# Layer 0 of a two-layer graph network: exchanged operands in the permuting matmuls, half of the low one-hots on VectorE, ranks in two items, parts of 57 to 94 tiles

## The chip, the cores and the metric

The kernel runs on one core of a Trainium2 chip. The metric is the device time of the whole program in microseconds (us); less is better. A core has five engines with an instruction queue each, taken in order: TensorE (PE), VectorE (DVE), ScalarE (ACT), GpSimd (POOL) and SyncE (SP, which only issues transfers here). Engines wait for each other by semaphores.

## The reference

A graph of 3125 nodes and 53125 edges, sorted by target `dst`; every node and every edge has 128 numbers. Layer 0 sums the rows of the targets for each source, layer 1 is an attention over the edges. Cut to what matters here:

```python
def _L0_gnn_ref(x, edge_index, W, b):            # row = src, col = dst
    agg = segment_sum(x[col], row, num_segments=n)
    deg = segment_sum(ones, row, num_segments=n)
    h = concatenate([x, agg / (deg[:, None] + 1e-06)], axis=1)
    return relu(h @ W + b)

# in _L1_gnn_ref
loop_sum = segment_sum(edge_attr, dst, num_segments=n)
cnt = segment_sum(ones, dst, num_segments=n)
...                                              # attention over the edges, softmax per dst
x = layernorm(x + L0(x));  x = layernorm(x + L1(x))
```

The edges come sorted by `dst`, but `agg` sums by `src`. So layer 0 sorts the edges by source on the chip, gathers the rows `x[dst]` in that order, and sums them. Beside that it makes `loop_sum` for layer 1, for which the order is right already.

## The kernel before

The nodes are 25 buckets of 128 (`NT`), the edges 425 tiles of 125 (`T`, `TE`). `layer0` (line 292) sorts the edges in five **parts** of 45, 86, 98, 98 and 98 tiles (`Plan.sizes`, line 173). A part goes through these steps:

- **rank**: the 25 buckets are taken in chunks of five (three chunks in part 0). For a chunk `mark_buckets` (602) writes a 0/1 matrix on DVE; on PE `count_chunk` (895) sums it and `sum_chunk` (905) ranks within the tile; on DVE `scan_chunk` (612) runs a scan over the counts and `place_chunk` (627) adds the two and takes a maximum per tile. `split_places` (639) turns the result, a place for each edge, into a high and a low number (`high_f`, `low_f`), and then releases ACT (`place_ready`).
- **perm**: for each group of four tiles a one-hot of the low number (`low`, 128 columns) and one of the high number (`high`, `T2` columns: 44, 84, 96, 96, 96) are made, one of them times the edge's value. `make_high` (656) makes `high` on DVE. `make_low` (501) makes `low` on ACT with two activations a tile (L510, L517); for the groups that `by_vector` (198) names (every second, third or fourth) DVE makes `low` too (L669) and a product (L673). `permute` (915) multiplies them on PE into `ps_v`, which puts every edge in its place. An fp32 matmul here is two passes, each with a weight load (PEld) of its own. Three buffers (`LB`) lie between makers and PE.
- **decode** (675): DVE reads `ps_v`, and its lower 12 bits, `row_idx`, release POOL to gather the part's rows (L483, one transfer for 128 rows, 416 in all, into a ring of 16 groups of four). The upper bits go over PE (`turn_sources`, 960) and ACT (L551) to `pick_sources` (967).
- **pairs**: 134 windows (`Q`) of four 128-row blocks. `make_onehot_s` (739) on DVE, `sum_src` (1000) on PE into the one bank `ps_g` (the last three alternate with `ps_a`, `sum_bank`, 422), `add_src` (733) on DVE into `src_sum`. POOL may run 16 groups ahead of the pairs (line 480).

The stream for `loop_sum` runs between: 113 windows **attr**, with four transfers each issued by SP (L454, four buffers, `AB`), one-hots from ACT (`make_onehot`, 490), `sum_attr` (986) on PE and `add_attr` (727) on DVE. It can start after "tiles", "upto", "pick", "nodes" and "slots" (lines 832 to 868, 1074 to 1084) have made its tables.

What sets the order is a list written by `Plan.steps` (226): steps 0 to 109, each with some pair, attr, rank and perm items and single ones (count, turn, loc, decode). PE, DVE and ACT all walk the same list and do their share of each item, in order. DVE adds the sum of a pair or attr at the beginning of the item that follows it (`add_last`, 782). In a rank item `r` of eight, DVE scans chunk `r-1`, marks `r+1` and places `r-3`; PE sums `r-2`, then counts `r`.

```python
            def sum_chunk(p, c):
                ...
                if p:
                    pe.wait_ge(chunk_placed, plan.chunk0[p] + c)
```

So PE's sum of a chunk waits until DVE has placed the chunk before it. After layer 0 come `nodes`, `attend` and `finish`, which the change leaves alone.

Of the kernel before, what the change touches and what calls it, by code (L numbers as in the profile page):

```python
# [25 lines left out]
BF16 = mybir.dt.bfloat16  # L26
# [6 lines left out]
P = 128  # L33
BANK = 512
U = 4
# [133 lines left out]
class Plan:  # L169


    def __init__(self, g):
        self.sizes = (45, 86, 98, 98, 98)
# [24 lines left out]
    def by_vector(self, n):  # L198

        p, i = self.groups[n]  # L200
        return i % (2, 3, 4, 4, 4)[p] == 0
# [24 lines left out]
    def steps(self, NB):  # L226
# [3 lines left out]
        prep = {11: "tiles", 12: "upto", 13: "pick", 14: "nodes", 15: "slots", 86: "edges", 87: "firsts", 89: "ends 0",  # L230
                91: "ends 1", 93: "flags", 95: "split"}
        once = {(0, 0): ("count", 0), (1, 0): ("turn", 0), (2, 0): ("loc", 0)}
        rank_at = (None, 0, 11, 31, 54)
        rank_to = (None, 1, 14, 34, 57)
        perm_at = (None, 2, 15, 35, 58)
        perm_to = (None, 9, 28, 51, 74)
        for p in range(1, NP):
            once[max(perm_at[p], 4), p] = ("count", p)
            once[perm_to[p] + 1, p] = ("turn", p)
            once[perm_to[p] + 2, p] = ("loc", p)  # L240
# [7 lines left out]
        while pairs <= self.Q or attr <= NB:  # L248
# [5 lines left out]
            pairs_due += 1.45 if j >= 8 else 0.0  # L254
# [7 lines left out]
            attr_due += 0.0 if j < 17 else 1.15 if j < 75 else 1.6  # L262
# [25 lines left out]
PART, T2MAX, NT_LAG = 98, 96, 24  # L288
# [3 lines left out]
def layer0(nc, g, m, a):  # L292
# [4 lines left out]
    AB, OB, LB = 4, 4, 3  # L297
# [7 lines left out]
    with ExitStack() as ctx:  # L305
# [9 lines left out]
        src_i = sb("src_i", [CR, CC, TE], I32)  # L315
        dst_i = sb("dst_i", [CR, CC, TE], I32)
# [12 lines left out]
        upto = m.attr_sum[:].rearrange("p n w -> p (n w)")[0:CR, 0:CC * K].rearrange("r (c k) -> r c k", c=CC)  # L329
# [3 lines left out]
        summed_c = spare[0:TE, NT * PART + 50:NT * PART + 50 + BANK]  # L333
# [21 lines left out]
        src2_i = sb("src2_i", [P, T2MAX], I32)  # L355
        src2_f = sb("src2_f", [P, T2MAX])
# [13 lines left out]
        rows = sb("gathered", [P, RING_G * U, P + 1])  # L370
# [12 lines left out]
        COUNT_BANKS = [ps_p, half_g[0], half_g[1]]  # L383
        SUM_BANKS = [ps_c, half_a[0], half_a[1]]

        src_in, dst_in, loaded, weights_in, preset = sem("src_in"), sem("dst_in"), sem("loaded"), sem("weights_in"), sem("preset")
# [11 lines left out]
        src2_ready, src2_turned, src2_copied, loc_found, loc_ready = (  # L398
# [23 lines left out]
        def sum_bank(q):  # L422

            return ps_a if q >= Q - U and q % 2 else ps_g
# [1539 lines left out]
```

## Time and profile before

| | us |
|---|---|
| median of 3 runs | 1469.17 (1469.03 to 1477.22) |
| the profiled execution: its own time | 1472.82 |
| its span, first instruction to last | 1471.0 |
| PE / DVE / ACT / POOL busy | 1106.2 / 1074.9 / 888.7 / 896.0 |
| mean granted TensorE clock | 0.903 |

The page's first part gives busy times. As matmuls are pipelined and their ends are modelled, a busy PE is not a PE at its peak. The second part cuts the span in 40 slices, the fifth groups instructions by line. Where an instruction waited, a row says how long its engine sat idle and what released it: `[4.34 <-DVE row_idx L681]`. A granted clock of 1.00 stands for 2.4 GHz, 0.50 for 1.2 GHz.

### The profile page before, as it was taken

To read this page: it belongs to the slowest core of one execution; us is meant where nothing else is said; L and a number is where in the kernel's file an instruction comes from. 1 tells how busy PE (TensorE), PEld (TensorE's weight loads), DVE (VectorE), ACT (ScalarE), POOL (GpSimd) and SP (SyncE) were. 2 spreads that over 40 slices of the span, in tenths; PEclk is the share of its full clock that TensorE was granted. 3 is DMA by queue.
4 is the path that set the end of the run, shared out by engine and by line. 5 is a ranking of instruction groups with operands and counts; after the bars stand their busy time and mean duration, and the time that the engine had idled before them with its cause. 6 is when DMAs were issued, how large, how long until landed. Compare 5 with 4: busy or idle time off the path is not lost. (4 is left out here: it accounts for less than half of the span.)

```text
span 1471.0 us, 29934 instructions
## 1 busy us (share of the span) xinstructions
PE 1106.2 (75%) x8067; PEld 988.3 (67%) x8067; DVE 1074.9 (73%) x2140; ACT 888.7 (60%) x2481; POOL 896.0 (61%) x896
## 2 busy tenths in 40 slices
PE   6396587669856987867897898887888788788860
PEld 5294477558745876766665787776877787777740
DVE  6755676667666755675556788898888898888866
ACT  5190299439944997573245865666666666666515
POOL 0756464675667567772006677777777777777404
PEclk9996589869977999999898999999899999999975
DMA  2111122323332334443111333333333333333101
GB/s 64 44 36 43 54 81 78 91 78 94 102 89 81 96 101 129 131 130 94 43 43 50 110 98 97 97 102 101 93 96 100 99 100 103 98 99 98 35 1 44
DMA packets 154726, 122.13 MB, mean 83 GB/s; under 512 B 19931, under 2 KB 139960, under 8 KB 154568
## 3 DMA queue, kind: packets, MB, share of 16 engines
q1 hardware_dynamic: 126888, 63.47, 15.3%
q0 software_dynamic: 27680, 56.74, 14.0%
q8 instruction: 75, 1.23, 0.3%
q14 instruction: 83, 0.68, 0.2%
HBM read 116.90 MB, written 3.24 MB: 82 GB/s over the span
## 5 line engine op out<-in xcount | busy, mean ns | idle before, releaser
L483 POOL DMA_INDIRECT gathered<-in_x,row_idx x416 | 417.2, 1003 | 254.7 <-issue 121.3
L1426 POOL DMA_INDIRECT xl<-xl_rows,src_idx x429 | 437.1, 1019 | 144.0 <-issue 128.3
L1704 PE MATMUL ps_cs<-w_e,attr_t 128*125 128x128 f32 x904 | 183.5, 286 | 0.0
L1705 PE MATMUL ps_cs<-src_sum,onehot_ct 128*125 x904 | 183.1, 286 | 0.0
L737 DVE TENSOR_TENSOR src_sum<-src_sum,ps_g 128x516 f32 x132 | 91.1, 690 | 109.3 <-PE ps_g L1010 102.1
L1010 PE MATMUL ps_g<-gathered,onehot_s 128*128 x1056 | 162.4, 303 | 0.2 <-DVE onehot_s L744 0.2
L929 PE MATMUL ps_w<-high,low 125*128 125x96 f32 (+2 forms) x850 | 136.5, 321 | 33.5 <-ACT low L517 21.7
L929 PEld LDWEIGHTS ps_w<-high,low 125*128 125x128 f32 x850 | 128.5, 235 | 39.0 <-ACT low L517 26.5
L1010 PEld LDWEIGHTS ps_g<-gathered,onehot_s 128*128 128x128 f32 x1056 | 149.0, 217 | 6.3 <-issue 1.1
L494 ACT ACTIVATE apart<-column,dst_lo 125x128 f32<-125x128 f32 x452 | 143.8, 389 | 6.4
L1439 ACT ACTIVATE apart<-column,dst_lo 125x128 f32<-125x128 f32 x452 | 144.2, 395 | 5.2 <-PEq L1131 5.2
L1704 PEld LDWEIGHTS ps_cs<-w_e,attr_t 128*125 128x125 f32 x904 | 145.5, 202 | 0.0
L1705 PEld LDWEIGHTS ps_cs<-src_sum,onehot_ct 128*125 128x125 f32 x904 | 144.5, 201 | 0.0
L1450 ACT COPY attr_t<-ps_ce 128x500 f32<-128x500 f32 x113 | 65.0, 575 | 126.5 <-PE ps_ce L1666 126.4
L510 ACT ACTIVATE apart_l<-column,low_f 125x128 f32<-125x128 f32 x293 | 93.1, 388 | 68.7 <-DVEq L652 64.8
L1731 PE MATMUL ps_m<-message,onehot_c 125*128 125x136 f32 x904 | 128.8, 286 | 0.0
L731 DVE TENSOR_TENSOR attr_sum<-attr_sum,ps_a 128x516 f32 x92 | 63.7, 692 | 83.7 <-PE ps_a L996 80.9
L517 ACT ACTIVATE low<-apart_l,value,minus_value 125x128 f32<-125x128 f32 x293 | 120.8, 482 | 6.5 <-PE ps_w L929 4.2
L1731 PEld LDWEIGHTS ps_m<-message,onehot_c 125*128 125x128 f32 x904 | 115.6, 193 | 5.5
L499 ACT ACTIVATE onehot<-apart 125x512 f32<-125x512 f32 x113 | 71.2, 630 | 77.3 <-PE ps_a L996 58.0
L1666 PE MATMUL ps_ce<-ident,attr_c 125*128 125x125 f32 x452 | 73.2, 287 | 54.6 <-issue 46.7
L996 PE MATMUL ps_a<-attr,onehot 125*128 125x129 f32 x736 | 104.1, 287 | 0.0
(318 smaller groups left out, 2279.8 us busy)
## 6 DMA issues: line engine op xcount, KB each, us to landing
attr<-in_ea SPq DMA_DIRECT2D x452, 62.5 KB
attr_c<-in_ea SPq DMA_DIRECT2D x452, 62.5 KB
xl<-xl_rows,src_idx POOLq DMA_INDIRECT x449, 3.3
gathered<-in_x,row_idx POOLq DMA_INDIRECT x416
xl_rows<-x_nodes SPq DMA_DIRECT2D x5, 320.0 KB, 2.5
out<-x SPq DMA_DIRECT2D x4, 320.0 KB
out<-x SPq DMA_DIRECT2D x1, 256.0 KB
src_i<-in_src SPq DMA_DIRECT2D x1, 207.5 KB
```

What stands on the lines that cost most here:

```text
L483: pool.indirect_dma_start(out=rows[:, k % (RING_G * U), 0:P], out_offset=None, in_=a["x"], in_offset=bass.IndirectOffsetOnAxis(ap=row_idx[ ...
L494: act.activation(apart[:, u, :], m.column[0:TE, :], ACT.Abs, bias=m.dst_lo[0:TE, j * U + u:j * U + u + 1], scale=-1.0).then_inc(apart_read ...
L510: act.activation(apart_l[:, u, :], m.column[0:TE, :], ACT.Abs, bias=low_f[:, p % 2, t:t + 1], scale=-1.0).then_inc(apart_l_ready, 1)
L517: act.activation(low[n % LB][:, u, :], apart_l[:, u, :], ACT.Relu, bias=value[:, t:t + 1], scale=minus_value[:, t:t + 1]).then_inc(low_rea ...
L929: mm = pe.matmul(ps_v[:, 0:T2], low[n % LB][:, u, :], high[n % LB][:, u, 0:T2], start=(t == 0), stop=(t == plan.sizes[p] - 1), skip_group_ ...
L996: mm = pe.matmul(bank[:, bass.ds(places[u], 1), 0:P + 1], onehot[j % OB][:, u, :], attr[j % AB][:, u, :], start=False, stop=(u == U - 1), ...
L1010: mm = pe.matmul(bank[:, bass.ds(numbers_of[u], 1), 0:P + 1], onehot_s[q % LB][:, u, :], rows[:, bass.ds(numbers_of[U + u], 1), :], start= ...
L1426: pool.indirect_dma_start(out=xl[off % RING][:, u, :], out_offset=None, in_=m.xl_rows, in_offset=bass.IndirectOffsetOnAxis(ap=m.src_idx[:, ...
L1439: act.activation(apart[:, u, :], m.column[0:TE, :], ACT.Abs, bias=m.dst_lo[0:TE, bass.ds(j * U + u, 1)], scale=-1.0).then_inc(apart_ready, 1)
L1704: pe.matmul(out, attr_t[off % 2][:, u, :], m.w_e[:], start=True, stop=False)
L1705: mm = pe.matmul(out, onehot_t[off % 2][:, u, :], m.src_sum[:, bass.ds(numbers_of["node", off][u], 1), 0:P], start=False, stop=True)
L1731: mm = pe.matmul(ps_m[:, bass.ds(numbers_of["window", w][u], 1), 0:W], onehot[w % RING][:, u, :], message[w % 2][:, u, :], start=False, st ...
```

## The change

Parts are 57, 86, 94, 94, 94 tiles (`T2` 56, 84, 92, 92, 92; part 0 has four chunks). On PE, `high` is now the stationary operand of `permute` and `low` the moving one, so the result comes out turned; `decode` copies it, has PE turn it back (`turn_edges`), and only then makes `row_idx`, while the upper bits need no turn and no copy on ACT any more. DVE makes the low one-hots of two groups in three (part 0) or every second group. A rank item either marks a chunk and places the one before, or counts, sums and scans one; there are 11 for a part with five chunks. `place_chunk` adds in place in PSUM. The pairs from `tail` on alternate between two banks. DVE adds a pair's sum after making the next item's one-hot, when that item is a pair or a perm. Twelve matmuls on zeros precede the first permute. There are six attr buffers instead of four (`src_i` and `dst_i` move into the gather ring), "upto" is bf16, and the list of steps has other places.

```diff
-        self.sizes = (45, 86, 98, 98, 98)
+        self.sizes = (57, 86, 94, 94, 94)
     def by_vector(self, n):
-        return i % (2, 3, 4, 4, 4)[p] == 0
+        return i % 3 < 2 if p == 0 else i % 2 == 0
-        rank_at = (None, 0, 11, 31, 54)
-        rank_to = (None, 1, 14, 34, 57)
-        perm_at = (None, 2, 15, 35, 58)
-        perm_to = (None, 9, 28, 51, 74)
+        rank_at = (None, 0, 13, 34, 56)
+        rank_to = (None, 3, 18, 40, 62)
+        perm_at = (None, 4, 19, 41, 63)
+        perm_to = (None, 10, 31, 53, 76)
-            pairs_due += 1.45 if j >= 8 else 0.0
+            pairs_due += 1.45 if j >= 7 else 0.0
-            attr_due += 0.0 if j < 17 else 1.15 if j < 75 else 1.6
+            attr_due += 0.0 if j < 19 else 1.15 if j < 78 else 2.0
-                put("rank", [(p, k) for k in spread(n + 3, rank_at[p], rank_to[p], j)], 0.7)
+                put("rank", [(p, k - 1) for k in spread(2 * n + 1, rank_at[p], rank_to[p], j)], 0.7)
-    AB, OB, LB = 4, 4, 3
+    AB, OB, LB = 6, 4, 3
+        tail = min(k[1] for k in order[order.index(("attr", NB)):] if k[0] == "pair") + 1
         def sum_bank(q):
-            return ps_a if q >= Q - U and q % 2 else ps_g
+            return ps_a if q > tail and (q - tail) % 2 else ps_g
...
             def place_chunk(p, c):
-                if plan.chunk0[p] + c:
-                    dve.wait_ge(chunk_placed, plan.chunk0[p] + c)
-                link(dve.tensor_tensor(summed_c[:, 0:width], base_all[:, cols], bank[0:TE, 0:width], ALU.add))
+                link(dve.tensor_tensor(bank[0:TE, 0:width], base_all[:, cols], bank[0:TE, 0:width], ALU.add))
             def decode(p):
-                link(dve.tensor_copy(edge_i[:, 0:T2], ps_v[:, 0:T2]))
+                dve.tensor_copy(edge_f[0:T2, :], ps_v[0:T2, 0:P]).then_inc(decoded, 1)
+                dve.wait_ge(decoded, p + 1)
+                link(dve.tensor_copy(src2_i[0:T2, :], edge_f[0:T2, :]))
+                dve.wait_ge(edges_turned, p + 1)
+                link(dve.tensor_copy(edge_i[:, 0:T2], ps_t[:, 0:T2]))
...
                     elif task == "rank":
                         p, r = which
+                        if r % 2:
+                            if (r + 1) // 2 < len(plan.chunks[p]):
+                                mark_buckets(p, (r + 1) // 2)
+                            if r >= 0:
+                                place_chunk(p, r // 2)
+                        else:
+                            scan_chunk(p, r // 2)
...
-                    mm = pe.matmul(ps_v[:, 0:T2], low[n % LB][:, u, :], high[n % LB][:, u, 0:T2], start=(t == 0),
+                    mm = pe.matmul(ps_v[0:T2, 0:P], high[n % LB][:, u, 0:T2], low[n % LB][:, u, :], start=(t == 0),
+            def turn_edges(p):
+                T2 = plan.T2[p]
+                pe.wait_ge(decoded, p + 1)
+                turned_bank_free()
+                pe.transpose(ps_t[:, 0:T2], edge_f[0:T2, :], m.ident[0:T2, 0:T2]).then_inc(edges_turned, 1)
+            for _ in range(12):
+                pe.matmul(half_g[1][:], m.zeros[:, 0:P], m.zeros[:], start=True, stop=True)
...
                     elif task == "rank":
-                        if 2 <= r < n + 2:
-                            sum_chunk(p, r - 2)
-                        if r < n:
-                            count_chunk(p, r)
+                        if r % 2 == 0:
+                            count_chunk(p, r // 2)
+                            sum_chunk(p, r // 2)
-                            mm = pe.matmul(half_a[0][:, 0:K], ones[:], upto[:, c, :], start=(c == 0), stop=(c == CC - 1))
+                            mm = pe.matmul(half_a[0][:, 0:K], ones_half[0:CR, :], upto[:, c, :], start=(c == 0), stop=(c == CC - 1))
```

## Rows read from the trace of the kernel before

**Rows 1.** The page: the span.
```profile
span 1471.0 us, 29934 instructions
```

**Rows 2.** Stretches of layer 0: busy time (instructions) by engine, granted clock, DMA share, GB/s.
```profile
core 0: us, PE busy (x) PEld busy (x) DVE busy (x) ACT busy (x) POOL busy (x), PEclk, DMA share, GB/s
68.00:113.00 45.00, 41.16 (x202) 39.31 (x203) 24.58 (x58) 40.66 (x112) 23.50 (x22) 1.00 0.12 35
113.00:178.00 65.00, 37.16 (x147) 27.26 (x146) 37.31 (x69) 3.58 (x3) 35.32 (x36) 0.60 0.18 50
178.00:263.00 85.00, 65.39 (x518) 61.43 (x518) 57.51 (x110) 80.58 (x224) 48.51 (x49) 0.91 0.27 77
263.00:320.00 57.00, 35.15 (x192) 29.41 (x193) 35.94 (x56) 13.52 (x36) 43.18 (x44) 0.67 0.30 83
320.00:408.00 88.00, 73.69 (x618) 68.29 (x617) 63.64 (x121) 85.56 (x238) 54.55 (x53) 1.00 0.34 96
551.00:676.00 125.00, 94.97 (x760) 85.67 (x758) 76.57 (x135) 82.48 (x217) 94.84 (x96) 0.96 0.48 129
```

**Rows 3.** Groups of instructions from 0 to 700 us: the gathers, and what POOL waited for.
```profile
L483 POOL DMA_INDIRECT gathered<-in_x,row_idx x416 | 417.2, 1003 | 254.7 <-issue 121.3 <-DVE row_idx L681 70.5 <-PE ps_g L1010 62.9
```

**Rows 4.** Timeline of POOL: a part's first gather (start, duration, idle before).
```profile
39.76 1.12 POOL L483 DMA_INDIRECT gathered<-in_x,row_idx  x1 [36.03 <-DVE row_idx L681]
...
113.44 0.94 POOL L483 DMA_INDIRECT gathered<-in_x,row_idx  x1 [15.54 <-DVE row_idx L681]
...
263.71 0.94 POOL L483 DMA_INDIRECT gathered<-in_x,row_idx  x1 [4.34 <-DVE row_idx L681]
...
551.82 0.94 POOL L483 DMA_INDIRECT gathered<-in_x,row_idx  x1 [7.36 <-DVE row_idx L681]
```

**Rows 5.** Timeline: the end of layer 0, two of its last adds.
```profile
701.62 0.69 DVE L737 TENSOR_TENSOR src_sum<-src_sum,ps_g 128x516 f32 x1 [1.12 <-PE ps_g L1010]
...
712.34 0.69 DVE L737 TENSOR_TENSOR src_sum<-src_sum,ps_a 128x516 f32 x1 [0.43 <-PE ps_a L1010]
```

**Rows 6.** Timeline of ACT: successive groups of low one-hots, then of attr one-hots.
```profile
95.36 1.28 ACT L510 ACTIVATE apart_l<-column,low_f 125x128 f32<-125x128 f32 x4
...
98.44 1.28 ACT L510 ACTIVATE apart_l<-column,low_f 125x128 f32<-125x128 f32 x4
...
646.48 1.28 ACT L494 ACTIVATE apart<-column,dst_lo 125x128 f32<-125x128 f32 x4
...
648.52 1.28 ACT L494 ACTIVATE apart<-column,dst_lo 125x128 f32<-125x128 f32 x4
```

**Rows 7.** Groups of DVE instructions, 320 to 408 us (count, busy us, mean ns).
```profile
L737 DVE TENSOR_TENSOR src_sum<-src_sum,ps_g 128x516 f32 x23 | 15.8, 689 | 8.2 <-PE ps_g L1010 6.7 <-issue 1.4
...
L669 DVE SCALAR_TENSOR_TENSOR low<-column,low_f 125x512 f32<-125x512 f32 (+1 forms) x7 | 4.5, 645 | 0.0
L673 DVE TENSOR_TENSOR high<-high,value 125x384 f32<-125x384 f32 (+1 forms) x7 | 3.7, 528 | 0.0
```

**Rows 8.** Timeline in the ranks of part 3: PE's sum, then DVE's add.
```profile
291.15 0.67 PE L912 MATMUL ps_w<-in_bucket,rank 125*125 125x490 bf16 x1 [4.29 <-DVE place_c L636]
...
294.52 0.69 DVE L737 TENSOR_TENSOR src_sum<-src_sum,ps_g 128x516 f32 x1 [2.83 <-PE ps_g L1010]
```

**Rows 9.** Timeline of weight loads: permutes (L929), a pair (L1010), an attr (L996).
```profile
72.62 6.90 PEld L929 LDWEIGHTS ps_w<-high,low 125*128 125x128 f32 x32
...
194.33 0.97 PEld L929 LDWEIGHTS ps_w<-high,low 125*128 125x128 f32 x8
...
195.42 0.97 PEld L996 LDWEIGHTS ps_a<-attr,onehot 125*128 125x128 f32 x8
...
292.24 1.84 PEld L1010 LDWEIGHTS ps_g<-gathered,onehot_s 128*128 128x128 f32 x8
```

**Rows 10.** Timeline: the "upto" matmuls of the preparation.
```profile
130.56 7.97 PE L1078 MATMUL ps_a<-attr_sum,ones 85*128 85x456 f32 x10 [1.72 <-DVE attr_sum L844]
```

**Rows 11.** Timeline of SP from 560 us on: attr transfers issued.
```profile
560.10 130.05 SPq L454 DMA_DIRECT2D attr<-in_ea  x163
```

More of the change, by code:

```diff
@@ L229, in steps @@
         plan = []
-        prep = {11: "tiles", 12: "upto", 13: "pick", 14: "nodes", 15: "slots", 86: "edges", 87: "firsts", 89: "ends 0",
+        prep = {13: "tiles", 14: "upto", 15: "pick", 16: "nodes", 17: "slots", 86: "edges", 87: "firsts", 89: "ends 0",
                 91: "ends 1", 93: "flags", 95: "split"}
-        once = {(0, 0): ("count", 0), (1, 0): ("turn", 0), (2, 0): ("loc", 0)}
-        rank_at = (None, 0, 11, 31, 54)
-        rank_to = (None, 1, 14, 34, 57)
-        perm_at = (None, 2, 15, 35, 58)
-        perm_to = (None, 9, 28, 51, 74)
+        once = {(1, 0): ("count", 0), (2, 0): ("loc", 0)}
+        rank_at = (None, 0, 13, 34, 56)
+        rank_to = (None, 3, 18, 40, 62)
+        perm_at = (None, 4, 19, 41, 63)
+        perm_to = (None, 10, 31, 53, 76)
         for p in range(1, NP):
             once[max(perm_at[p], 4), p] = ("count", p)
-            once[perm_to[p] + 1, p] = ("turn", p)
-            once[perm_to[p] + 2, p] = ("loc", p)
+            once[perm_to[p] + 1, p] = ("loc", p)
         def spread(count, first, last, j):
@@ L313, in psum @@
             return ctx.enter_context(nc.psum_tensor(name, shape, F32))
-        src_i = sb("src_i", [CR, CC, TE], I32)
-        dst_i = sb("dst_i", [CR, CC, TE], I32)
+        rows = sb("gathered", [P, RING_G * U, P + 1])
+        early = rows[:].rearrange("p k w -> p (k w)")
+        src_i, dst_i = (early[0:CR, h * CC * TE:(h + 1) * CC * TE].bitcast(I32).rearrange("r (c e) -> r c e", c=CC)
+                        for h in range(2))
         prev_i = sb("prev_i", [CR, CC], I32)
@@ L469, in _ @@
             pool.memset(ones[:], 1.0).then_inc(preset, 1)
-            pool.memset(rows[:, :, P:P + 1], 1.0).then_inc(preset, 1)
             pool.memset(m.x[:, NT - 1, :], 0.0).then_inc(preset, 1)
@@ L475, in _ @@
                 pool.memset(attr[b][:, :, P:P + 1], 1.0).then_inc(preset, 1)
+            pool.wait_ge(src_ready, 2)
+            pool.wait_ge(dst_ready, 1)
+            pool.memset(rows[:, :, P:P + 1], 1.0).then_inc(rows_preset, 1)
+            pool.wait_ge(rows_preset, 1)
             for j in range(G):
@@ L545, in _ @@
                         fill(m.attr_sum[:], (g.NT + U - 1) * (P + 1)).then_inc(attr_added, 1)
-                    elif task == "turn":
-                        p = which[0]
-                        act.wait_ge(src2_turned, p + 1)
-                        if p:
-                            act.wait_ge(loc_found, p)
-                        act.copy(src2_t[0:plan.T2[p], :], ps_t[0:plan.T2[p], 0:P]).then_inc(src2_copied, 1)
                     elif task == "firsts":
@@ L798, in _ @@
                 for task, *which in tasks:
-                    add_last(*last)
-                    last = (task, which[0]) if task in ("pair", "attr") else (None, 0)
+                    if task not in ("pair", "perm"):
+                        add_last(*last)
                     if task == "pair":
@@ L881, in _ @@
                         split_rows()
+                    if task in ("pair", "perm"):
+                        add_last(*last)
+                    last = (task, which[0]) if task in ("pair", "attr") else (None, 0)
             add_last(*last)
@@ L938, in turned_bank_free @@
                 wait_before(pe, pairs_ready, turns["count"])
-                wait_before(pe, src2_copied, turns["turn"])
+                wait_before(pe, idx_ready, turns["turn"])
                 wait_before(pe, loc_ready, turns["loc"])
@@ L1069, in _ @@
                         count_pairs(which[0])
-                    elif task == "turn":
-                        turn_sources(which[0])
+                    elif task == "decode":
+                        turn_edges(which[0])
                     elif task == "loc":
```

84 lines of the change are left out of this document (38 added, 46 removed).

## Prediction, written before the changed kernel ran

> **What bounds the kernel now.** I read the page first [rows 1], then the timeline to find where layer 0 ends: its last add to `src_sum` begins at 712.34 us [rows 5], so it takes 713 of 1471.0 us. The other 758 us are left alone; what the change is worth is what it takes off the 713.
>
> I cut the 713 at two events of each part: the first low one-hot on ACT (ranks done) and the first gather (decode done) [rows 2, 4]. A phase, from one decode to the next, is a rank stretch and a perm stretch:
>
> | | ranks | perm | decode |
> |---|---|---|---|
> | part 0 | | | 39.8 |
> | part 1 | to 68 (28) | to 113 (45) | 113.4 |
> | part 2, preparation | to 178 (65) | to 263 (85) | 263.7 |
> | part 3 | to 320 (57) | to 408 (88) | 408 |
> | part 4 | like part 3 | like part 3 | 551.8 |
> | rest | | | end at 713 (161) |
>
> The first candidate is the gathers. One costs 1003 ns and 121.3/398 = 0.305 us of issue, so 1.31 us, and 416 of them 544 us; POOL stood idle for 254.7 - 121.3 = 133 us in that time, 70.5 waiting for `row_idx` and 62.9 for pairs that free the ring [rows 3]. POOL is no bound as it is, but a floor: started at 40 and never idle, it would end at 584.
>
> Perm stretches: ACT is busy 40.7 of 45, 80.6 of 85, 85.6 of 88 us, where PE has 84% and DVE 72% of the last [rows 2]. ACT sets them. A group of four low one-hots takes it 98.44 - 95.36 = 3.08 us, an attr 2.04 [rows 6]; in part 3, 18 groups and some 15 attrs are 55 + 31 = 86.
>
> Rank stretches: nobody is busy (PE 62%, DVE 63% of 57 us), and the granted clock is 0.67, 0.60 with the preparation [rows 2]. They run as a chain: PE stood 4.29 us for `place_c` before a sum, and DVE then 2.83 us for a pair that PE had queued behind that sum [rows 8].
>
> The rest: 163 attr transfers were issued in 130.05 us with no wait among them [rows 11]; an attr is four, so 3.19 us. No other engine is full there (PE 76%, ACT 66%, DVE 61%) [rows 2]. SP's issuing sets this stretch.
>
> **The change part by part.**
>
> *Part 0.* 57 tiles instead of 45, and a fourth chunk: a quarter more of about 10 us of DVE work before the first permute, less the wait between two places, plus 2 us. Then 114 passes instead of 90. How fast depends on the clock. The permutes with 84 moving columns ran at 6.90/32 = 0.216 us a pass, those with 96 later at 0.97/8 = 0.121; a pair shows 1.84/8 = 0.23 where the granted clock is 0.67 [rows 2, 9]. 0.121 fits 2.4 GHz, the others 1.2 GHz. The page gives 1.00 for 68 to 113, though the passes there are slow; I go by the passes. In the changed kernel zeros of 512 columns come first, and each pass moves 128 columns. At the slow price the 90 passes of before are 19.4 of the first 39.8 us, and 114 would be 25. At the fast one they are 14, and the makers are the limit: ACT four groups and a tile, 13 us, DVE ten groups of at most 1.2 us and the buckets of the other parts, 15. I take the fast one: 39.8 + 2 - 19.4 + 15 + 1.3 for the longer decode (below) are 39, and 2 for a start at the slow price make the first gather 41 us; slow passes throughout add 9.
>
> *Exchanged operands.* A pass now loads 92 columns and moves 128, instead of 128 and 96. The nearest rows: an attr pass, 128 loaded and 129 moved, goes at the same 0.97 us for eight as a permute with 96 [rows 9]. So the price stays, 0.121 fast and 0.23 slow. (Against this stands a rule of the Trainium skill, "TensorE: Matmul & The Clock Gate", section "Back-to-back issue gap": the gap of lone matmuls grows with the moving columns. By it a pass would cost a third more, 0.16 us, an estimate of some 7 us more PE time in a part of 94 tiles; by the rows it is nothing, and the sum goes by the rows.) The decode now needs a copy, a turn on PE and a second copy before `row_idx`: about 1.3 us more, on the path, five times; the copy on ACT that goes was off it. Behind DVE's wait for the turn stand the next one-hot and the last add; PE is at that item anyway.
>
> *Low one-hots.* In a part of 94 tiles 12 groups leave to DVE, so ACT keeps 12 (the last has two tiles) instead of 18: 11 x 3.08 + 1.6 = 35.5 us instead of 55. DVE makes 12 instead of 7: 5 x (645 + 528) ns = 5.9 us more [rows 6, 7]. The new list puts fewer other items in the perm steps: 15 pairs and 15 attrs in part 3 instead of 23 and 20. ACT then has 35.5 + 31 = 66 us; PE had 73.7 and now has (30 x 1.12 + 24 x 0.9)/(43 x 1.12 + 25 x 0.9) of it, 57 us, with 1.12 us a pair or attr and 0.9 a group from the same rows (eight passes and two clears); DVE 63.6 - 8 x 1.37 - 5 x 0.69 + 5.9 = 55. The three now lie close together, and each waits for the others in order. If ACT still paced it, 66; if each item cost its dearer side, a group of DVE's 1.7 us and a pair 1.25, then 12 x 1.7 + 12 x 0.9 + 15 x 1.25 + 15 x 1.12 and 5 of single items make 72, and hand-overs put it up to 80. I take 76 for parts 3 and 4 (were 88), 76 for part 2 (19 pairs, 14 attrs; was 85), and for part 1, 11 groups on ACT instead of 14, 36 instead of 45.
>
> *Ranks in two items.* PE's sum no longer stands before the next pair with its place still to come: the place lies an item earlier. For five chunks DVE has 17 us of marks, scans and places either way. But the stretch now has seven rank steps instead of four and takes 13 pairs and 11 attrs instead of 9 and 7: DVE 13 x 1.25 + 11 x 0.62 + 17 + 3 = 43 us, PE 24 x 1.12 + 6 = 33 fast or 58 slow. Between 45 and 58; I take 54 (was 57). Part 1, with no pairs in it, goes from 28 to 24: five places each waited for their sum, and now the mark of the next chunk lies between. The preparation is shorter by the "upto" matmuls: ten fp32 passes took 7.97 us [rows 10]; in bf16 they are five, at most 4 us. The tables' other matmuls stay. With 12 pairs instead of 8: 60 (52 to 70; was 65).
>
> *Rest.* At decode 4 SP may now stand six attrs ahead, not four. 47 attrs less six at 3.19 us are 131, and 5 us to the last add; before it was 47 less four, 137, and 5. Then ten pairs remain, where the seven of before have 161 - 142 = 19 us. With one bank an add had to wait 1.12 us for PE, with two 0.43 [rows 5], and one-hots lie between: 1.3 us each, 13. Together 149 instead of 161. The steps' "2.0 attrs" cost nothing more and gain nothing, as SP gives one in 3.19 us.
>
> The sum: 41 + 24 + 36 = 101 (decode 1, was 113); + 60 + 76 = 237; + 54 + 76 + 130 for the fourth phase = 497; + 149 = 646. POOL allows it: its 92 gathers take 120 us of a phase of 130, and part 0 now gives it 56 gathers, 73 us, before it needs part 1. 713 - 646 = 67 us less: the profiled span would be 1404, and 1469.17 - 67 = 1402 the median (the profiled run's own 1472.8 is 0.25% above that).
>
> **The rivals.**
>
> *Gathers become the bound.* If ranks and perms come down to 45 + 66, POOL's 120 us a phase decides: 40 + 544 - 120 = 464 for decode 4, + 149 = 613, so 1369. For it: ACT held 97% in a perm stretch, so lists can be followed closely. Against: three engines at 85% at once. Chance 0.17.
>
> *Rank items keep their price.* Eight items took 47 of part 3's 57 us, 5.9 each. Eleven at that price are 65, with 6 before them 71 instead of 54: three times 17 takes 51 of the 67 back, 1453. For it: granted clock 0.67 and more pairs in the stretch. Chance 0.10.
>
> *Rank steps keep their price.* The four steps took 11.75 us each. Seven are 82 + 6 = 88, 34 more than forecast, three times 102: 1504, slower. It decides against the change from 54 + 67/3 = 76 us for a rank stretch on. Against: what filled a step was the wait that goes. Chance 0.05.
>
> *Longer passes.* If the moving columns set the pass and PE the perm, 188 x 0.04 = 7.5 us in each of three parts and 7 in part 1: 1402 + 29 = 1431. The attr rows speak against it. Chance 0.08.
>
> *The clock doesn't rise in part 0 and 1.* Nine us, and 172 x 0.1 = 17 in part 1: 1428. Chance 0.08.
>
> **How the numbers follow.** The forecast, 1402, has 0.52 with its own range 1380 to 1425. With the gathers below (1369) and the longer passes and the slow clock above (1431, 1428) 0.85 is covered; the range is 1366 to 1438. A measurement of this kernel can tell about 1% from no change, so faster means below 1454.5: forecast, gathers, passes, clock and half of the rank items, 0.88 in round numbers; within 1% the other half and some of the steps, 0.07; slower 0.05.
>
> **What would show it.** The last add of layer 0 at about 646. ACT well below 90% busy in the perm stretches, which last 70 to 80 us. Rank stretches of 45 to 58 us with a higher granted clock than 0.67. First gather near 41 us; idle before part 1's first gather 0 instead of 15.5. SP issuing four transfers in 3.2 us without a wait after decode 4. Permute passes of 0.12 us with 128 moving columns. The prediction is wrong if rank stretches pass 70 us, or if DVE in a perm stretch is near full and the stretch above 85.

## The result, and the profile after

The changed kernel takes 1378.66 us (median of four runs, 1374.87 to 1382.77) where the kernel before takes 1469.1; the ratio is 0.9377 with a 95% interval of 0.9338 to 0.9417. The profiled execution is the fastest of the four: 1374.87 us, span 1373.0. So it lies 4 us under the median, and a difference of less than about 5 us between the ends of layer 0 in two single profiles says little.

The last add to `src_sum` ends at 615.3 us, where before it ended at 713; what follows takes 758 us in both. So the whole gain lies in layer 0: 98 us between the two profiles, 90 between the medians, where I had forecast 67. In the table the column "before" has the cuts of the prediction. After the change the gathers no longer start with a decode, so there a rank stretch ends with `place` and a perm stretch with the start of `row_idx`; in the kernel before these lie within 0.5 us of the prediction's cuts.

| | before | forecast | after |
|---|---|---|---|
| first gather | 39.8 | 41 | 39.4 |
| ranks 1, perm 1 | 28, 45 | 24, 36 | 19.5, 37.7 |
| decode 1 | 113.4 | 101 | 95.5 |
| ranks 2 with preparation, perm 2 | 65, 85 | 60, 76 | 61.1, 67.6 |
| decode 2 | 263.7 | 237 | 224.2 |
| ranks 3, perm 3 | 57, 88 | 54, 76 | 46.5, 63.7 |
| ranks 4, perm 4 | 143.6 together | 130 together | 46.5, 72.1 |
| decode 4 | 551.8 | 497 | 453.0 |
| rest | 161 | 149 | 162.3 |
| end of layer 0 | 713 | 646 | 615.3 |

Everything up to decode 4 came out 44 us better than forecast, and the rest after it 13 us worse. The windows of the changed kernel show the stretches (columns: window, length, then busy time and count of PE, PEld, DVE, ACT, POOL, then granted clock, DMA share, GB/s); they answer to [rows 2]:

```profile
58.00:96.00 38.00, 31.67 (x235) 29.16 (x235) 31.75 (x75) 30.82 (x84) 30.38 (x26) 0.86 0.16 44
157.00:224.00 67.00, 60.98 (x514) 57.59 (x514) 58.83 (x115) 61.03 (x171) 52.37 (x49) 0.97 0.35 100
224.00:271.00 47.00, 34.17 (x269) 29.27 (x267) 40.31 (x68) 17.86 (x48) 35.73 (x38) 1.00 0.42 116
271.00:334.00 63.00, 56.89 (x473) 53.99 (x474) 54.50 (x107) 58.32 (x164) 48.97 (x47) 0.95 0.37 105
381.00:453.00 72.00, 60.79 (x501) 57.56 (x501) 58.34 (x116) 64.66 (x181) 56.16 (x53) 0.93 0.37 104
453.00:593.50 140.50, 107.31 (x830) 97.15 (x831) 81.27 (x139) 82.36 (x216) 107.58 (x109) 0.93 0.47 128
593.50:615.30 21.80, 15.03 (x108) 13.34 (x106) 12.33 (x19) 0.00 (x0) 2.79 (x3) 0.91 0.05 13
```

In part 3's perm stretch (271 to 334) PE, DVE and ACT are busy 57, 55 and 58 of 63 us, all three near 90%; before, ACT alone was. The rank stretch (224 to 271) runs at a granted clock of 1.00, where it was 0.67.

POOL is what stands out. The gathers, and what POOL waited for in layer 0 (this fence is the page's group and two rows of POOL's waits between 0 and 620 us: in total, times, longest), answer to [rows 3, 4]:

```profile
L488 POOL DMA_INDIRECT gathered<-in_x,row_idx x416 | 431.0, 1036 | 156.7 <-issue 124.4
POOL gathered L488 <- DVE row_idx L684: 30.2, 1, 30.2
POOL gathered L488 <- PE ps_g L1015: 2.1, 7, 0.3
```

There is one wait for `row_idx`, that before the very first gather. From 39.4 to 596.9 us the 416 gathers run without a gap, 557.5 / 416 = 1.34 us each, and layer 0 ends 18 us after the last. Before, POOL waited 133 us, 36 of them ahead of its first gather [rows 3, 4]; now it waits 32, 30 of them ahead of its first. It has become a full queue: at that pace it reaches the end of part 3 at 39.4 + 324 x 1.34 = 474, 21 us after decode 4.

### The profile page after: what moved, and what is told of

Its sections match the earlier page's. It is cut to its first block and busy times, and to the rows that moved or that the text cites. A ratio compares the mean times of both kernels' runs of the same rounds, so it can differ in the third digit from the quotient of the medians.

```text
span 1373.0 us, 29774 instructions
## 1 busy us (share of the span) xinstructions
PE 1069.8 (78%) x8076; PEld 955.3 (70%) x8076; DVE 1088.3 (79%) x2198; ACT 818.5 (60%) x2284; POOL 911.3 (66%) x898
## 5 line engine op out<-in xcount | busy, mean ns | idle before, releaser
L488 POOL DMA_INDIRECT gathered<-in_x,row_idx x416 | 431.0, 1036 | 156.7 <-issue 124.4
L1015 PE MATMUL ps_g<-gathered,onehot_s 128*128 x1040 | 154.6, 296 | 0.0
L1015 PEld LDWEIGHTS ps_g<-gathered,onehot_s 128*128 128x128 f32 x1040 | 141.5, 210 | 5.0 <-issue 0.2
L933 PE MATMUL ps_w<-low,high 125*92 125x128 f32 (+2 forms) x850 | 115.4, 285 | 11.1 <-DVE high L670 6.7
L933 PEld LDWEIGHTS ps_w<-low,high 125*92 125x92 f32 (+2 forms) x850 | 103.9, 163 | 13.9 <-DVE low L666 9.8
L134 PE MATMUL ps_g<-zeros 128*128 128x258 bf16 x260 | 54.1, 293 | 67.6 <-DVE src_sum L738 37.4
L1001 PE MATMUL ps_a<-attr,onehot 125*128 125x129 f32 x728 | 100.3, 282 | 0.0
L515 ACT ACTIVATE apart_l<-column,low_f 125x128 f32<-125x128 f32 x197 | 62.7, 387 | 60.2 <-DVEq L649 58.6
L745 DVE SCALAR_TENSOR_TENSOR onehot_s<-column,loc 128x512 f32<-128x512 f32 x134 | 91.3, 683 | 6.2 <-PE ps_g L1015 4.8
## 6 DMA issues: line engine op xcount, KB each, us to landing
attr<-in_ea SPq DMA_DIRECT2D x452, 62.5 KB
attr_c<-in_ea SPq DMA_DIRECT2D x452, 62.5 KB
```

The lines of the kernel that those rows point to most:

```text
L488: pool.indirect_dma_start(out=rows[:, k % (RING_G * U), 0:P], out_offset=None, in_=a["x"], in_offset=bass.IndirectOffsetOnAxis(ap=row_idx[ ...
L745: dve.scalar_tensor_tensor(onehot_s[q % LB][:], repeat(m.column[:], 1, U), 0.0, repeat(loc[:, q * U:(q + 1) * U], 2, P), ALU.add, ALU.is_e ...
L933: mm = pe.matmul(ps_v[0:T2, 0:P], high[n % LB][:, u, 0:T2], low[n % LB][:, u, :], start=(t == 0), stop=(t == plan.sizes[p] - 1), skip_grou ...
L1001: mm = pe.matmul(bank[:, bass.ds(places[u], 1), 0:P + 1], onehot[j % OB][:, u, :], attr[j % AB][:, u, :], start=False, stop=(u == U - 1), ...
L1015: mm = pe.matmul(bank[:, bass.ds(numbers_of[u], 1), 0:P + 1], onehot_s[q % LB][:, u, :], rows[:, bass.ds(numbers_of[U + u], 1), :], start= ...
```

## The experiments

**Which transfer holds the end.** Three kernels leave transfers out: one gather of four after the first 16 groups, one attr tile of four in the last 44 attrs, and both.

```
-                for u in range(U):
+                for u in range(U if j < RING_G else U - 1):
                     k = j * U + u
                     pool.indirect_dma_start(
...
-                for u in range(U):
+                for u in range(U if j < NB - 44 else U - 1):
                     sp.dma_start(attr[j % AB][:, u, 0:P], ...
```

> The changed kernel, with every group of gathers after the first 16 cut from four to three (the fourth slot of the ring keeps an old row): 88 of 416 gathers are left out, 118 us of POOL's work. Theory 1 (since the change the gathers are the bound of layer 0, with SP's issuing close behind): the last gather comes some 50 us earlier, near 547, POOL now stands idle before parts 2 to 4, and layer 0 ends where SP's attrs allow it: their last add at 593.5 plus eight pairs of 1.9 us, 607 to 611 instead of 615.3; 1371 to 1375 us beside 1379. Theory 2 (SP's issuing or the order of the steps sets the end and POOL is full only by chance): the end stays at 615, 1379.

> The changed kernel, with the last 44 attrs transferred as three tiles instead of four (the fourth keeps an old tile): SP issues 44 transfers less after decode 4, 35 us of its 142. Theory 1 (gathers): the attrs end near 560 and POOL's last gather stays at 597, so layer 0 still ends at 613 to 616; 1377 to 1380 us. Theory 2 (SP): the end falls with the attrs to 595 or less; 1360.

> Both cuts together. Theory 1 (two bounds, gathers first and SP 5 us behind them): neither holds the end any more, the steps' own work does: after decode 4 at 453 some 47 attrs and 48 pairs at 1.12 us each on PE, 106 us, and a tail: layer 0 ends at 570 to 580, 1334 to 1345 us, far more than the two cuts gave alone. Theory 2 (SP alone): the same as the cut of SP's transfers alone, 1360.

| | time, ratio to before (95%) | decode 4 | last attr add | last gather | end of layer 0 |
|---|---|---|---|---|---|
| changed kernel | 1378.7, 0.9377 (0.9338 to 0.9417) | 453.0 | 593.5 | 596.9 | 615.3 |
| 88 gathers less | 1366.2, 0.9287 (0.9251 to 0.9322) | 446.4 | 578.5 | 550.3 | 603.7 |
| 44 attr tiles less | 1374.1, 0.9337 (0.9303 to 0.9371) | 450.7 | 574.2 | 592.6 | 607.5 |
| both | 1345.8, 0.9133 (0.9102 to 0.9165) | 448.6 | 564.0 | 543.1 | 585.1 |

(The kernel before took 1469.1 us beside the changed kernel and 1472.4 to 1473.1 us beside those of the experiments, so ratios compare better than times.) Alone the cuts are worth 12 and (within the uncertainty) 5 us, together 33. That is the picture of two chains side by side, the gathers and the attrs: each hides what the other's removal would give. The numbers fit theory 1 only roughly: the gathers gave 12 us where I expected 4 to 8, the attrs alone ended layer 0 at 607.5, between the two theories' 613 and 595, and both together at 585.1, not at 570 to 580. PE's waits after decode 4 show the exchange (total, times, longest); first the changed kernel:

```profile
PE ps_a L134 <- DMA attr<-in_ea: 14.7, 8, 2.9
PE ps_g L134 <- DMA gathered<-in_x,row_idx: 8.6, 6, 2.5
PE ps_w L134 <- DMA attr<-in_ea: 3.1, 5, 0.7
```

With fewer attr tiles PE waits for the gathers instead; with fewer gathers it waits for the attrs. One row of each, in that order:

```profile
PE ps_g L134 <- DMA gathered<-in_x,row_idx: 19.4, 10, 3.9
```

```profile
PE ps_a L134 <- DMA attr<-in_ea: 15.3, 12, 1.9
```

Behind the last attr add neither chain holds the end of the changed kernel. The kernel without both kinds of transfers had its last gather at 543.1, 21 us ahead of its last attr add, and its tail is as long as that of the changed kernel (21.8 us, last row of the windows above):

```profile
564.00:585.10 21.10, 14.42 (x105) 12.48 (x103) 12.46 (x20) 0.00 (x0) 0.00 (x0) 0.92 0.00 1
```

In both tails PE waits for no transfer, only for DVE's adds (4.1 us in each), beside under 2 us of issue. Eleven adds of pairs stand there: the list of steps puts them behind the last attr.

**The shares of the low one-hots.** One line goes back:

```
-        return i % 3 < 2 if p == 0 else i % 2 == 0
+        return i % (2, 3, 4, 4, 4)[p] == 0
```

> The changed kernel with the old shares of low one-hots (ACT makes three of four in parts 2 to 4 again, two of three in part 1, one of two in part 0). By the bound of the gathers: ACT's six more groups of 3.08 us each lengthen perm 2 to 4 by 12 to 15 us and perm 1 by 6, the first gather by 4; of these 51 us POOL's slack (19 us before part 1, 3 before part 2, 16 and 20 before parts 3 and 4) hides a part: decode 2 near 246 and decode 4 near 503 make POOL wait 15 and 10 us, layer 0 ends at 646; 1409 us. If the gathers weren't the bound all 51 would show: 1430. If the shares were worth nothing because DVE's added work pays them back: 1379 to 1383.

It took 1421.9 us, ratio 0.9648 (0.9595 to 0.9701). The perm stretches are 48, 76, 76 and 82 us instead of 38, 68, 64 and 72, and the first gather comes 5 us later; decode 4 is at 497.1, 44 us later, and layer 0 ends at 658.8, 43.5 us later. My sum of the stretches was near (51), but what I took off for POOL's slack was wrong (I expected 1409 us). Nothing of the 44 us was hidden at the end, and the rest after decode 4 still took 162 us, because now the attrs, not the gathers, came last (last gather 616.7, last attr add 633.8). ACT is again the engine that fills the stretch, 73.6 of 75.6 us; this is part 3's perm window of that kernel:

```profile
293.90:369.50 75.60, 60.91 (x476) 56.83 (x477) 50.25 (x98) 73.61 (x206) 57.64 (x56) 0.91 0.34 97
```

**The order of the rank work.** The new steps, with the old eight items in them (PE's side is shown; DVE walks the old items too):

```
-                        if r % 2 == 0:
-                            count_chunk(p, r // 2)
-                            sum_chunk(p, r // 2)
+                        if 2 <= r < n + 2:
+                            sum_chunk(p, r - 2)
+                        if r < n:
+                            count_chunk(p, r)
...
-                put("rank", [(p, k - 1) for k in spread(2 * n + 1, ...
+                put("rank", [(p, k) for k in spread(n + 3, ...
```

> The changed kernel with the rank work in its old eight items a part (PE's sum for a chunk stands two items behind its count, and its place one item behind that), in the same steps. Theory 1 (the new order is what shortened the rank stretches, since PE's sum no longer stands before a pair with its place still to come): the stretches of parts 2 to 4 go from 61, 46.5 and 46.5 us to 69, 55 and 55, part 1's from 19.5 to 24, PE's wait for place_c from 8 us to over 40; decode 4 comes 31 us later, and as the rest after decode 4 took 162 us in three kernels so far, layer 0 ends near 646; 1409 us. Theory 2 (the sum and reduce in PSUM shortened them, not the order): stretches within 2 us of the changed kernel's, 615 to 620; 1379 to 1384.

It took 1424.8 us, ratio 0.9659 (0.9615 to 0.9703). The rank stretches went to 24.5, 69.5, 65.0 and 66.1 us; for parts 3 and 4 that is 19 us more each, twice what I expected, and close to the 71 us that the rival of the rank items had in the prediction. Decode 4 is at 498.9, layer 0 ends at 660.4. The place of the time is the one expected, PE's wait for `place_c`; but the clock goes with it: the stretch of part 3 had a granted clock of 0.84 here and 1.00 in the changed kernel, and PE was busy 41 us instead of 34 (first row). Then the wait, in the kernel before, in the changed kernel and in this one:

```profile
235.70:300.70 65.00, 41.41 (x268) 35.93 (x266) 40.62 (x66) 17.80 (x46) 49.28 (x51) 0.84 0.34 96
```

```profile
PE ps_w L912 <- DVE place_c L636: 55.5, 16, 4.7
```

```profile
PE ps_w L916 <- DVE place_c L633: 4.7, 10, 0.8
```

```profile
PE ps_w L918 <- DVE place_c L633: 49.2, 15, 5.7
```

**The place sum in PSUM.** The sum goes to a scratch row in SBUF again and is reduced from there.

```
-                link(dve.tensor_tensor(bank[0:TE, 0:width], base_all[:, cols], ...
-                dve.tensor_reduce(place_c[:, c, 0:n], bank[0:TE, 0:width]...
+                link(dve.tensor_tensor(summed_c[:, 0:width], base_all[:, cols], ...
+                dve.tensor_reduce(place_c[:, c, 0:n], summed_c[:, 0:width]...
```

> The changed kernel with the sum of base and rank written to a scratch row in SBUF and reduced from there, as before, instead of in its PSUM bank. Theory 1 (only the reduce's own price counts): its reduce costs 0.95 instead of 0.62 us, five or six times a part, 2 us a rank stretch; decode 4 comes 6 to 9 us later, layer 0 ends at 621 to 624; 1385 to 1388 us. Theory 2 (this is why the stretches came out at 46.5 and not at the 54 that I had forecast): 54 us each, layer 0 at 640; 1403. Theory 3 (hidden): 615, 1379.

It took 1386.9 us, ratio 0.9411 (0.9393 to 0.9429); layer 0 ends at 623.8, decode 4 at 459.6. The times' intervals overlap, so the whole program alone does not settle it. The profile is that of theory 1: the first gather 2 us later, the rank stretches of parts 1 to 3 longer by 2.0, 3.4 and 2.7 us, that of part 4 no longer. The reduce's own price differs as expected; rows of the changed kernel's DVE by shape, then the row of this kernel, then the same shape in the kernel before, which also reduced from SBUF:

```profile
L633 DVE TENSOR_REDUCE place_c<-ps_w 125x94 f32<-125x470 f32 x15 | 9.7, 647 | 0.5
L633 DVE TENSOR_REDUCE place_c<-ps_w 125x86 f32<-125x430 f32 x5 | 3.0, 605 | 0.2
```

```profile
L636 DVE TENSOR_REDUCE place_c<-x 125x94 f32<-125x470 f32 (+3 forms) x24 | 22.9, 952 | 0.8
```

```profile
L636 DVE TENSOR_REDUCE place_c<-x 125x86 f32<-125x430 f32 x5 | 4.9, 986 | 0.2
```

**Zeros, operands and the clock.** Four kernels: the changed one without its twelve matmuls of zeros; the changed one with the old operands and decode; the kernel before with the new operands and decode (and, as in the changed kernel, with the rest of the bucket and value tables made ahead of decode 0); and the old operands again, but with 128 moving columns, those past the part's count being zero.

```
-                    mm = pe.matmul(ps_v[0:T2, 0:P], high[n % LB][:, u, 0:T2], low[n % LB][:, u, :], ...
+                    mm = pe.matmul(ps_v[:, 0:T2], low[n % LB][:, u, :], high[n % LB][:, u, 0:T2], ...
...
+                    mm = pe.matmul(ps_v[:, 0:P], low[n % LB][:, u, :], high[n % LB][:, u, :], ...
```

> The changed kernel without the twelve matmuls of zeros ahead of part 0's permutes. Theory 1 (they raise the clock for part 0): the first 40 passes go at the slow 0.216 us instead of 0.15 and the rest at slow too, 114 x 0.07 = 8 us; first gather 45 to 48, decode 1 as much later; as POOL has 19 us in hand before part 1 and 3 before part 2, layer 0 ends 5 to 8 us later; 1384 to 1387. Theory 2 (DVE paces part 0 at any clock): first gather 38.5 to 40, 1379.

> The changed kernel with the permutes' operands as before (low one-hots loaded, 84 to 92 high columns moved), the old decode and the turn of the sources with its copy on ACT. Theory 1 (the exchange costs a turn on the path to row_idx and nothing else; a pass has one price either way): first gather 1.3 us earlier, 38.1, every decode 1.3 us shorter, decode 4 near 447 to 448, passes still 0.11 to 0.12 us; layer 0 ends 4 to 5 us earlier, 610; 1374. Theory 2 (passes with more moving columns cost more): passes of 0.09 us instead of 0.12 and layer 0 another 3 to 8 us earlier; 1367 to 1371. Theory 3 (the exchange gains, since the old order turns and copies the sources a step later, and pairs start later): 618 to 620, 1382 to 1384.

> The kernel before with the exchange of the permutes' operands alone (and the decode that goes with it; no zeros ahead of part 0). Theory 1 (the exchange itself lets the clock stand at its upper level in parts 0 and 1, whatever else is changed): the passes of parts 0 and 1 take 0.109 us instead of 0.213; first gather at 33 to 36 instead of 39.8, decode 1 at 102 to 106 instead of 113; the later decodes each pay 1.3 us for the turn, layer 0 ends at 703 to 708 instead of 713; 1459 to 1464 us. Theory 2 (something else in the changed kernel raised the clock: more low one-hots from DVE, the other sizes): passes stay at 0.213, five turns are paid, layer 0 ends near 719; 1475.

> The changed kernel with the old operands again, but every pass moving 128 columns of the high one-hots, those past the part's count being zero (three buffers of 128 columns, filled once). Theory 1 (it's the number of moving columns that goes with the clock): passes of parts 0 and 1 at 0.109 to 0.121 us, first gather at 37 to 39.5, layer 0 at 609 to 616; 1373 to 1380 us. Theory 2 (it's the number of loaded columns, or which one-hot is loaded): passes at 0.213 in part 0 and most of part 1 as with the old operands, first gather 45, layer 0 at 625 to 629; 1390.

| | time, ratio (95%) | a pass in parts 0, 1 and 2 | first gather | decode 1 | decode 4 | end of layer 0 |
|---|---|---|---|---|---|---|
| changed kernel | 1378.7, 0.9377 | 0.109, 0.109, 0.109 | 39.4 | 95.5 | 453.0 | 615.3 |
| no zeros | 1378.9, 0.9380 (0.9336 to 0.9425) | 0.109, 0.109, 0.109 | 39.9 | 96.1 | 458.4 | 620.9 |
| old operands | 1391.1, 0.9455 (0.9419 to 0.9492) | 0.213, 0.213, 0.112 | 45.4 | 104.1 | 462.7 | 627.5 |
| old operands, 128 moved | 1377.1, 0.9349 (0.9303 to 0.9396) | 0.112, 0.112, 0.112 | 38.5 | 93.5 | 451.5 | 617.3 |
| before | 1472.4 and 1473.1 beside these | 0.213, 0.213, 0.112 | 39.8 | 113.0 | 551.3 | 713.0 |
| before with the new operands | 1472.7, 0.9998 (0.9968 to 1.0028) | 0.109, 0.110, 0.109 | 37.1 | 107.5 | 551.9 | 716.1 |

(A pass is the median distance of two matmuls of a permute in the trace.) The zeros are worth nothing: the clock is up without them. The exchange is what goes with it. In part 0 the passes with 128 moving columns ran at the upper level in every kernel of this table, those with 44 or 56 moving columns at the lower one. Two windows of the kernel with the old operands, and its matmuls and loads from 26 to 36 us (duration min, median, max):

```profile
27.00:32.00 5.00, 5.00 (x26) 5.00 (x25) 3.34 (x9) 2.80 (x9) 0.00 (x0) 0.50 0.00 0
32.00:38.00 6.00, 6.00 (x30) 6.00 (x29) 3.84 (x9) 3.00 (x9) 0.00 (x0) 0.50 0.01 3
L936 PEld LDWEIGHTS ps_w<-high,low x49: 333/333/334, 25.7 to 35.9; 125*128 125x128 f32 x49
L936 PE MATMUL ps_w<-high,low x48: 419/420/421, 25.8 to 35.8; 125*128 125x56 f32 x48
```

The same of the kernel with the old operands and 128 moving columns, the weights still 128 columns wide; then the loads of the changed kernel, 56 columns wide:

```profile
27.00:32.00 5.00, 3.81 (x32) 3.49 (x31) 4.86 (x13) 3.37 (x10) 0.00 (x0) 1.00 0.00 0
32.00:38.00 6.00, 5.12 (x44) 4.75 (x43) 4.26 (x16) 2.54 (x6) 0.00 (x0) 1.00 0.01 3
L940 PE MATMUL ps_w<-high,low x70: 275/275/377, 25.7 to 36.0; 125*128 125x128 f32 x70
L940 PEld LDWEIGHTS ps_w<-high,low x68: 186/192/192, 26.5 to 35.9; 125*128 125x128 f32 x68
```

```profile
L933 PEld LDWEIGHTS ps_w<-low,high x70: 126/130/130, 25.9 to 36.0; 125*56 125x56 f32 x70
```

At a granted 0.50 (1.2 GHz) PE is busy without a gap and sets part 0; at 1.00 (2.4 GHz) the same loads take 192 instead of 333 ns and PE waits for the makers. So the exchange is worth 12 us here, and not because of what it does to the decode: with 128 columns moved in the old order the whole 12 us come back. The two kernels differ in the columns moved (and in the one fill of the buffers); which property of them the chip acts on is not read from this.

On the kernel before the same exchange gives the same fast passes and no time at all. Part 1's perm stretch, which PE would now do sooner, is filled by ACT there:

```profile
61.60:107.50 45.90, 32.48 (x203) 29.14 (x204) 25.28 (x63) 40.94 (x112) 27.10 (x25) 0.79 0.14 38
```

So decode 1 comes 5.5 us earlier, and decode 4 no earlier than before. I had expected 703 to 708 us for the end of layer 0 and it was 716.

**A second issuer, and other sizes.** Nothing is left out here: ACT issues the fourth tile of each of the last 44 attrs; and the same with parts of 45, 98, 94, 94 and 94 tiles.

```
+                        k = j + 4
+                        if NB - LATE <= k < NB:
+                            act.wait_ge(attr_summed, k - AB + 1)
+                            tile, = numbers(nc, act, m.tile_i, k * U + U - 1, 1, T - 1)
+                            act.dma_start(attr[k % AB][:, U - 1, 0:P], a["ea"][bass.ds(tile * TE, TE), :])...
```

> The changed kernel with the fourth tile of each of the last 44 attrs issued by ACT instead of SP, three items ahead of its use: nothing is left out. Theory 1 (SP's issuing and the gathers both stand just ahead of the end): SP is 35 us shorter after decode 4, as in the kernel with 44 transfers less, and ACT has the room (82 of 140 us busy, 35 more); layer 0 ends at 607 to 611 instead of 615.3; 1370 to 1375 us. Theory 2 (ACT's waits for a free attr buffer stand before its one-hots and hand the gain back): 613 to 620, 1377 to 1384.

> The same with parts of 45, 98, 94, 94 and 94 tiles instead of 57, 86, 94, 94 and 94. Theory 1 (the gathers run without a gap from their first to the last, so the end moves with the first): first gather at 35 to 37 instead of 39.4, layer 0 another 3 us earlier than with ACT's share alone, 603 to 608; 1367 to 1372 us. Theory 2 (part 1, now larger, delays decode 2, which had 3 us in hand): POOL waits before part 2 and the gain is gone; 607 to 613, 1371 to 1377.

With ACT's help the kernel took 1378.1 us, ratio 0.9372 (0.9335 to 0.9408); the last attr add is at 595.7 and layer 0 ends at 617.2. My theory 1 fell. The time is one that theory 2 gave, but its reason is not seen: ACT's 44 issues took 0.5 us each, and PE had no wait for ACT's one-hots after decode 4. What grew is the issue itself, and SP's wait for free buffers (12 us between 460 and 583, where it was 6). The attr transfers (duration of an issue in ns, min, median, max; first and last start); first the changed kernel from 340 to 440 us and from 440 us on, then the kernel with the second issuer, then the ones with 44 tiles and with 88 gathers less, all from 440 us on:

```profile
L456 SPq DMA_DIRECT2D attr<-in_ea x88: 260/263/492, 340.3 to 438.5; - x88
L456 SPq DMA_DIRECT2D attr<-in_ea x176: 259/304/1039, 442.6 to 584.0; - x176
```

```profile
L457 SPq DMA_DIRECT2D attr<-in_ea x136: 261/376/1764, 440.9 to 586.3; - x136
L552 ACTq DMA_DIRECT2D attr<-in_ea x44: 501/502/566, 452.1 to 578.6; - x44
```

```profile
L456 SPq DMA_DIRECT2D attr<-in_ea x131: 260/263/383, 440.0 to 565.1; - x131
```

```profile
L456 SPq DMA_DIRECT2D attr<-in_ea x172: 259/304/1192, 441.8 to 571.3; - x172
```

176 transfers of one issuer take 141.4 us, 0.81 each (0.80 before, [rows 11]); 180 of two issuers take 145.4, again 0.81. An issue with a median of 0.26 us between 340 and 440 takes up to 1.0 and 1.8 us here. So SP's issuing does not set this pace: with a quarter of the transfers taken from it, the rest took longer each. I read it as transfers that pass at 0.81 us with SP standing behind them. The gathers account for little of it: with 88 fewer, 172 transfers took 129.5 us, 0.76 each. (The Trainium skill, "DMA: Bandwidth & Descriptors", section "Issuing engines are not separate DMA queues", says that transfers started by different engines run on the same 16 DMA engines, and that a second issuer only saves the time to start them; this run agrees, 0.81 and 0.81.) The DMA engines are busy 47% of that window, so what paces the transfers was not settled.

The other sizes bring the first gather to 32.7 us, 6.7 earlier, and POOL still has no gap; but its gathers take 1.348 us on average instead of 1.340, so the last one ends only 3.4 us earlier, and layer 0 2 us (613.3). The kernel took 1376.8 us, ratio 0.9351 (0.9319 to 0.9384): within the uncertainty of the changed kernel, and a time that theory 2 gave (1371 to 1377). But its reason is not seen: decode 2 came at 224.5, as in the changed kernel, and POOL did not wait before part 2. No kernel that computes everything was measurably faster than the changed one.

## Why the prediction was right, and where its steps were not

The median, 1378.7, lies in the range (1366 to 1438), and the side was right. The forecast itself, 1402, was 23 us too high. In the profiles it was 31 too high, two misses of opposite sign: 44 us too much up to decode 4, 13 too little behind it. (The other 8 us: the profiled execution of before lay about 4 us above its median, that of the changed kernel 4 under.) So it was partly luck that the range held: the first miss alone would have meant 1358, below it. The chances for "faster" add up to 0.90 by the prediction's own terms, not 0.88.

*The parts on the path.* What each part is worth at decode 4, from the kernels that undo it: shares 44.1 us, rank items 45.9, operands 9.7, the place in PSUM 6.6; in all 106, where the whole change moved decode 4 by 98. Within the spread of single profiles they add up, so up to decode 4 no sign is seen that one part hid another. The other sizes, the deeper attr ring, the two banks for the last pairs, "upto" in bf16 and DVE's later add of a pair were not undone alone.

*Perm stretches: mechanism right, size too small.* ACT was what held them, and half of its low one-hots on DVE freed them. I forecast 76 us and it was 63.7 in part 3. Two terms were too large: ACT's floor, where it was busy 58 us and not 66, and the hand-overs, for which I went up from 66 to 76 because three engines would lie close together. The stretch is only 5 us longer than ACT's busy time.

*Rank stretches: 54 forecast, 46.5 measured.* Of 45 to 58 I took a value near the upper end, which was PE's sum at the slow clock. The lower end was right: DVE's sum was 43 us and it was busy 40, PE's 33 fast and it was busy 34, at a granted clock of 1.00 instead of 0.67 [rows 2]. The wait that the new order removes, seen as 4.29 us at one place [rows 8], was 55.5 us in all in the kernel before and 49 in the changed kernel with the old items. The place in PSUM, which I gave no price at all, is 2 to 3 us of the stretches of parts 1 to 3.

*Rank items as a rival.* Its price was right for the wrong kernel: eight items in the new steps do give 65 to 66 us a stretch. It lost because the new items don't keep that price.

*Exchanged operands and zeros: the step failed, the sum did not.* For the fast price in part 0 I named the zeros and the 128 moving columns side by side, and I priced the exchange itself at nothing but a longer decode. The runs tell the two apart: without zeros nothing changes, with the old operands parts 0 and 1 run at 0.213 us a pass and 12 us are lost. I had compared an attr pass with a permute of 96 columns, both at the upper level [rows 9], where the price indeed does not depend on the columns: 0.109 for 128 moved and 92 loaded, 0.112 for 92 moved and 128 loaded, 0.112 for 128 and 128. That is also against the estimate of 0.16 us worked out from the Trainium skill, "TensorE: Matmul & The Clock Gate", section "Back-to-back issue gap": no run showed it. The slow clock as a rival was priced at 26 us for both parts and measured 12.

*The rest: 149 forecast, 162.3 measured.* It was 161.7 before, and between 161 and 166 in every kernel here that left nothing out. I took six attrs off for SP standing ahead, 3.19 us each for the others, and 13 us for the last ten pairs. The last attr add came 140.5 us after decode 4 (forecast 136) and the tail took 21.8 (forecast 13). The mis-sized term is the tail: eleven adds of pairs stand in it, at 2 us each instead of ten at 1.3, and no transfer holds them. From the first of them to the fourth 9 us pass, from there to the eleventh 11. The price of 3.19 us per attr was right, but its cause was named wrongly: SP's issuing does not set it (the run with the second issuer).

*Gathers as the bound.* I gave this rival 0.17 and 613 us for the end of layer 0; it was 615.3, and POOL did run without a gap. But by its own working decode 4 would have been held at 464, and it was at 453. The gathers hold the decodes little (with 88 fewer, decode 4 came 7 us earlier); they fill the time behind them, and with the attrs hold the stretch up to the last attr add. A gather takes 1.34 us, not 1.31. Of the 133 us for which POOL "stood idle", 36 lay ahead of its first gather, where no change to the later parts can use them.

*Signs.* The first gather, the rank stretches, the higher clock, no idle time before part 1's first gather and SP's 3.2 us per four came as said, though SP did wait 6 us for free buffers. The permute passes, at 0.109 us, the end of layer 0 and the perm stretches came out lower than said. ACT's share of the perm stretches did not: 93% in part 3's, where I had said well below 90%.

## What to carry to other kernels

When several engines run one list of items in order, price a reordering by all the waits of its kind in the trace, not by the one that was looked at; here 4 us seen at one place were 55 us of waits, and undoing the new order cost 46 us on the path. Before a stretch is shortened, add up the queues that only pass through it (here 416 gathers and 452 tile transfers): they can be the next bound, and where two of them run side by side, leaving out one shows less than it holds. Then look at what is left once both have ended: here 21 us of the list's own order. A transfer queue that is "issuing without a wait" may be waiting inside the issue: compare the issue's duration with the same line in a quiet stretch.

## What the runs showed of the hardware

- A max-reduce over a strided view was cheaper from PSUM than from SBUF on DVE: 605 ns in the changed kernel against 986 in the kernel before, for 125 x 430 elements.
- Weight loads of 128 fp32 columns took 333 ns at a granted 0.50 and 192 at 1.00, of 56 columns 130 at 1.00; passes followed each other at 0.213 us at the lower level (128 columns loaded) and at 0.109 to 0.112 at the upper (44 to 128 loaded).
- In the kernel before, the windows give a granted clock of 1.00 for 68 to 113 us [rows 2] while its passes take 0.213 us; in the kernel with the old operands the same price stands beside 0.50. The trace of the kernel before has no clock record ahead of 108 us, and a stretch without one counts as 1.00; there the price of a pass is the safer reading.
- The issue of an attr transfer of 62.5 KB on SP took a median of 0.26 us between 340 and 440 us; after decode 4 it took up to 1.0 us, and up to 1.8 where ACT issued too, with the DMA engines busy 47 and 48% of the time.
